# Slots 4 and 5 by scalar compares, a square on ScalarE instead of GpSimd, and new written orders, in a graph kernel of a GCN and a PNA layer

## The chip, the cores and the metric

The kernel runs on one core of one Trainium2 chip. The time is device time in microseconds, the median of the runs of one program; lower is better. Five engines take part: TensorE (PE, with its weight loads as PEld), VectorE (DVE), ScalarE (ACT), GpSimd (POOL) and SyncE (SP, which issues the loads).

## The reference, cut to what matters

There are 32 graphs (B) of 256 nodes, each node with 64 features, and one dense weighted adjacency `adj` per graph, with some nine neighbours a node.

```python
h = relu(adj @ (x @ W0 + b0)); h = relu(adj @ (h @ W1 + b1)); h = relu(adj @ (h @ W2 + b2))
x = layernorm(x + (h @ Wout + bout) * nodemask)
h_mod[n, m] = concat(x[n], x[m]) @ W_pre + b_pre          # u[n] + v[m]
deg  = adj.sum(-1)
mean = sum_m(adj * h_mod) / max(deg, 1)
std  = sqrt(relu(sum_m(adj * h_mod**2) / max(deg, 1) - mean**2) + eps)
mx, mn = max and min of h_mod over m with adj > 0
m    = concat(mean, mx, mn, std)
m_all = concat(m, m * log(deg+1)/4.86, m * 4.86/log(deg+1))
x = layernorm(x + concat(x, m_all) @ W_post + b_post)
```

## The kernel before, in words

One graph after the other goes through some forty steps; each step is a small function of the graph's number `b`, which waits on semaphores, issues a few instructions on one engine and increments semaphores. The order of the steps on each engine is written out by hand as three functions of a turn `t`: `opening(t)` for the first four turns, `turn(t)` for the long middle part, `closing(t)` for the last ones. `every_turn` (line 338) runs them for t from -1 on. A call such as `uv(t - 2)` means that in turn t this engine works on the graph that came in two turns earlier, so up to seven graphs are in flight. Nothing is scheduled by a program: an engine takes its list in order, and whoever is late holds up what is behind it on its own list. SP loads the adjacency and the features of a graph ahead of its turn.

The steps in the order in which a graph meets them:

- TensorE turns the adjacency over (`turn_adj`, L486), ScalarE copies it (`copy_adjT`), VectorE makes a 0/1 mask (`get_mask`, L1365), TensorE counts with it (`count` and `rank`) and the three GCN layers follow (`agg0`, `h1`, `msg_1` L515, `agg1` L524, `msg_2` L531, `agg2`, `out_mm` L548), each closed by a ReLU or copy on ScalarE or a bias on VectorE.
- VectorE's `count`, `select_keys`, `find_places` and `make_perm` (L1437) order the nodes by their number of neighbours; `turn_perm` (L591) turns that permutation, `number` (L606) and `copy_code` give every node's neighbours a rank.
- After the first layernorm, `turn_x1` (L619), ScalarE's `copy_x1T` (L1016) and `uv` (L632) make u and v; `high_part` and GpSimd's `low` split v into two f16 parts.
- Maximum and minimum: for each of 14 neighbour ranks ("slots", of CAPS nodes each) VectorE writes a one-hot matrix in f16. Slots 0 to 3 come from `make_onehots` (L1498, a compare with one scalar per slot), the others from `match_onehots` (L1512, a compare with a table `numbers`, one group of GROUPS at a time). TensorE's `slots` (L667, L668) picks the neighbours' values with them into PSUM, and VectorE's `take_best` (L1524) reduces each unit (0 to 6) to its maximum.
- Mean and variance: `sum_neighbours` (L645) on TensorE, `scale_q` (L1055) and others on ScalarE; on GpSimd `square_q1` (L1927, then L1930) makes the square of the first moment and subtracts it.
- `best_rest` (L1562), `turn_best`, `turn_ms` (L700), `finish` (L715, L716), GpSimd's `combine`, VectorE's second layernorm statistics and ScalarE's `norm2` and the store end the graph. Every second turn ScalarE loads two activation tables (for the logarithm of `log_deg` and for the root of `std`).

The weights of the PNA layer arrive by eight loads that SP issues in the first turn, among them Wst and Wmx; `scale_weights` on VectorE (L1340 to L1346) waits for all eight:

```python
dve.wait_ge(w_loaded, 16 * N_W)
v.tensor_scalar(Wuv[0:D + 1, 0:2, :], Wuv[0:D + 1, 0:2, :], SCALE, None, ALU.mult).then_inc(wscaled, 1)
v.tensor_tensor(Wuv[0:D, 2, :], Wuv[0:D, 2, :], ident[0:D, 0:D], ALU.add).then_inc(wx_ready, 1)
dve.wait_ge(wscaled, 1)
v.tensor_tensor(Wsq[:, :], Wuv[0:D, 1, :], Wuv[0:D, 1, :], ALU.mult).then_inc(wsq_ready, 1)
```

and TensorE's `sum_squares` (L469), once in the program, waits for Wsq. `split_bout` (L1325 to L1335) prepares the bias of `out_mm`. `keep_busy` (L439) puts matmuls without a use into TensorE's list in the opening and at the end.

Of the kernel before, what the change touches and what calls it, by code (L numbers as in the profile page):

```python
# [6 lines left out]
def gcn_pna_program(nc, x, adj, nodemask, W0, b0, W1, b1, W2, b2, Wout, bout,  # L7
# [15 lines left out]
    GROUPS = ((4, 5), (5, 6), (6, 8), (8, 14))  # L23
# [24 lines left out]
    with ctx:  # L48
# [384 lines left out]
        def _(pe):  # L433
# [285 lines left out]
            def opening(t):  # L719
                if live(t - 2):  # L720
                    out_mm(t - 2, 1)
                if live(t - 1):
                    turn_perm(t - 1)
# [4 lines left out]
                if first(t - 2):  # L728
                    turn_shift()
                if live(t - 3):  # L730
                    sum_neighbours(t - 3)
                if live(t - 1):
                    number(t - 1)
                    agg1(t - 1)
                if live(t - 3):
                    slots(t - 3, 0)
                    slots(t - 3, 1)
                if live(t):
                    agg0(t)
                if live(t - 3):  # L740
                    slots(t - 3, 2)
                if live(t - 1):
                    msg_2(t - 1)
                if live(t):
                    count(t)
                    rank(t)
                    if first(t):
                        keep_busy(2, pS[0])
# [4 lines left out]
                if live(t - 3):  # L753
                    slots(t - 3, 3)
                    slots(t - 3, 4)
                if live(t):
                    h1(t)
                if live(t - 1):
                    agg2(t - 1)
                if live(t):  # L760
                    sum_places(t)
                    if first(t):
                        keep_busy(4, pS[0])
                if live(t - 2):
                    uv(t - 2)
                if first(t - 1):
                    sum_squares()
                if live(t):
                    msg_1(t)
                if live(t - 1):  # L770
                    out_mm(t - 1, 0)

            def turn(t):
                if live(t - 2):
                    out_mm(t - 2, 1)
                if live(t - 1):
                    turn_perm(t - 1)
                if live(t - 4):
                    slots(t - 4, 5)
                    slots(t - 4, 6)  # L780
                if live(t - 3):
                    sum_neighbours(t - 3)
                if live(t):
                    turn_adj(t)
                if live(t - 1):
                    number(t - 1)
                    agg1(t - 1)
                if live(t - 4):
                    turn_best(t - 4)
                if live(t - 3):  # L790
                    slots(t - 3, 0)
                    slots(t - 3, 1)
                if live(t):
                    agg0(t)
                    rank(t)
                if live(t - 1):
                    msg_2(t - 1)
                if live(t):
                    count(t)
                if live(t - 4):  # L800
                    turn_ms(t - 4)
                if live(t - 2):
                    turn_x1(t - 2)
# [9 lines left out]
                if live(t - 3):  # L813
                    slots(t - 3, 3)
                if live(t - 4):
                    finish(t - 4)
                if live(t - 1):
                    out_mm(t - 1, 0)
                if live(t - 3):
                    slots(t - 3, 4)  # L820
                if live(t):
                    msg_1(t)

            def closing(t):
                if live(t - 2):
                    out_mm(t - 2, 1)
                if live(t - 4):
                    if t - 4 == B - 1:
                        keep_busy(2, pG1)
                    slots(t - 4, 5)  # L830
                if live(t - 1):
                    turn_perm(t - 1)
                if live(t - 4):
                    if t - 4 == B - 1:
                        keep_busy(2, pG1)
                    slots(t - 4, 6)
                if live(t):
                    turn_adj(t)
                if live(t - 3):
                    sum_neighbours(t - 3)  # L840
                if live(t - 1):
                    number(t - 1)
                    agg1(t - 1)
# [1204 lines left out]
```

## Time and profile before

| | us |
|---|---|
| median of 3 runs | 440.37 |
| lowest and highest of them | 439.84, 440.48 |
| the profiled execution, its time | 439.93 |
| the profiled execution, its span | 438.1 |

The span runs from the first to the last instruction of the trace; the 1.83 us between span and time lie around it. The page of the profile gives the share of busy time of each engine over the span: PE 97%, PEld 88%, DVE 92%, ACT 81%, POOL 53%. A turn begins, in what follows, where TensorE starts the first `turn_adj` matmul of a graph (L486): at 9.73, 16.25, 22.95 and 34.51 us for the second to the fifth graph, and then every 12.84 us up to 355.51 (25 turns).

### The profile page before, as it was taken

How to read it: one execution, taken by the hardware profiler on the slowest of the kernel's cores; microseconds unless marked ns; L12 is line 12 of the kernel's file. 1: busy time of each engine (PE TensorE's matmuls, PEld its weight loads, DVE VectorE, ACT ScalarE, POOL GpSimd, SP SyncE). 2: the span in 40 equal slices, each digit the busy share in tenths (PEclk: the TensorE clock that was granted, in tenths of full speed). 3: DMA queues.
4: the chain of work that ended last, by engine and by line, in shares of the span. 5: the costliest groups of instructions: out<-in, count | busy, mean ns of one | idle time of the engine just before them, and what ended most of it. 6: DMA issues, size and time to landing. Idle time of an engine off the chain costs nothing. (4 is left out here: it accounts for less than half of the span.)

```text
span 438.1 us, 14473 instructions
## 1 busy us (share of the span) xinstructions
PE 423.8 (97%) x4028; PEld 385.0 (88%) x4028; DVE 403.2 (92%) x1679; ACT 355.9 (81%) x1140; POOL 234.4 (53%) x549
## 2 busy tenths in 40 slices
PE   8999999999999999999999999999999999999881
PEld 6899999999999999999999999999999999998661
DVE  4799999999999999999999999999999999999950
ACT  3668789798888979888897988889798888979672
POOL 4056556555555565655456554655655465656631
PEclk9999999999999999999999999999999999999997
DMA  4211111011111101111110111111011110000000
GB/s 125 79 32 33 32 33 36 17 31 38 37 37 33 37 15 32 38 38 38 31 39 14 32 37 38 40 31 32 20 31 39 39 38 8 7 9 8 9 7 23
DMA packets 28249, 14.20 MB, mean 32 GB/s; under 512 B 19333, under 2 KB 28166, under 8 KB 28166
## 3 DMA queue, kind: packets, MB, share of 16 engines
q1 hardware_dynamic: 18630, 10.80, 8.9%
q10 hardware_dynamic: 9536, 2.42, 2.3%
q8 instruction: 37, 0.61, 0.6%
q14 instruction: 46, 0.38, 0.3%
HBM read 11.12 MB, written 2.10 MB: 30 GB/s over the span
## 5 line engine op out<-in xcount | busy, mean ns | idle before, releaser
L1524 DVE TENSOR_REDUCE best<-pS 128x32 f32<-128x256 f32 (+10 forms) x352 | 152.2, 469 | 4.3 <-PE pS L668 4.2
L667 PE MATMUL pS<-onehot,vhi 128*128 128x252 f16 (+8 forms) x704 | 112.8, 233 | 0.8 <-DVE best L1524 0.7
L668 PE MATMUL pS<-onehot,vlo 128*128 128x252 f16 (+8 forms) x704 | 112.6, 232 | 0.0
L667 PEld LDWEIGHTS pS<-onehot,vhi 128*128 128x128 f16 x704 | 66.5, 97 | 4.4 <-DVE best L1524 1.8
L668 PEld LDWEIGHTS pS<-onehot,vlo 128*128 128x128 f16 x704 | 66.2, 97 | 3.7
L1512 DVE TENSOR_TENSOR onehot<-code,numbers 128x480 f16<-128x480 f16 (+2 forms) x128 | 56.5, 457 | 0.0
L1913 POOL TENSOR_TENSOR ratio<-deg,rdeg 128x2 f32<-128x2 f32 x32 | 6.7, 208 | 58.7 <-DVE rdeg L1543 58.7
L1886 POOL TENSOR_TENSOR vfull<-vv,shift 128x128 f32<-128x128 f32 x32 | 14.6, 456 | 41.7 <-ACT vv L1024 25.0
L645 PE MATMUL pU<-vv,adjT 128*128 128x129 f32 x256 | 35.8, 282 | 0.0
L524 PE MATMUL pG<-adjT,msg 128*128 128x256 f32 x128 | 34.7, 393 | 0.0
L715 PE MATMUL pC<-Wst,msmx 128*128 128x192 f32 x128 | 33.6, 345 | 0.9 <-ACT msmx L1090 0.9
L1498 DVE TENSOR_SCALAR onehot<-code 128x512 f16<-128x512 f16 x128 | 34.4, 308 | 0.0
L1956 POOL TENSOR_TENSOR za<-scaled 128x128 f32<-128x128 f32 x32 | 14.6, 455 | 35.9 <-ACT scaled L1102 35.9
L539 PE MATMUL pG<-adjT,msg 128*128 128x256 f32 x128 | 33.1, 381 | 0.0
L499 PE MATMUL pG<-adjT,xa 128*65 128x256 f32 x128 | 32.8, 378 | 0.3 <-ACT adjT L956 0.3
L716 PE MATMUL pC<-Wmx,msmx 128*128 128x192 f32 x128 | 31.2, 326 | 0.0
L645 PEld LDWEIGHTS pU<-vv,adjT 128*128 128x128 f32 x256 | 31.0, 191 | 0.0
L1938 POOL TENSOR_TENSOR ms<-ru,q 128x128 f32<-128x128 f32 x32 | 14.9, 464 | 26.9 <-ACT ru L1063 26.9
L1950 POOL TENSOR_TENSOR var<-su,vb 128x128 f32<-128x128 f32 x32 | 21.6, 674 | 9.2 <-ACT su L1071 5.7
L632 PE MATMUL pU<-Wuv,x1T 65*128 65x192 f32 x128 | 26.4, 328 | 0.0
L1016 ACT ACTIVATE x1T<-pU 65x256 f32<-65x256 f32 x32 | 12.2, 380 | 16.8 <-PE pU L619 15.6
L1123 ACT ACTIVATE zo<-z,nb,rs 128x64 f32<-128x64 f32 x64 | 25.2, 458 | 0.4 <-DVE nb L1488 0.4
(176 smaller groups left out, 1373.3 us busy)
## 6 DMA issues: line engine op xcount, KB each, us to landing
adjn<-in_adj_dram SPq DMA_DIRECT2D x32, 256.0 KB, 2.7
xa<-in_x_dram SPq DMA_DIRECT2D x32, 64.0 KB, 2.0
out_dram<-zo ACTq DMA_DIRECT2D x32, 64.0 KB, 1.7
bias<-in_L_gnn_b_dram ACTq DMA_DIRECT2D x2, 64.0 KB, 3.3
Wst<-in_L_gnn_W_post_dram SPq DMA_DIRECT2D x2, 48.0 KB
Wmx<-in_L_gnn_W_post_dram SPq DMA_DIRECT2D x2, 48.0 KB
W1s<-in_L_gnn_W_dram ACTq DMA_DIRECT2D x1, 64.0 KB, 2.8
W2s<-in_L_gnn_W_dram ACTq DMA_DIRECT2D x1, 64.0 KB, 3.3
```

The lines of the kernel that those rows point to most:

```text
L499: ins = mm(pG1[0:D + 1, 0:N], xa[:, xat, mh, :], adjT[:, at, mh, :], start=(mh == 0), stop=(mh == 1))
L524: ins = mm(pG2[:, 0:N], msg1[:, mh, :], adjT[:, at, mh, :], start=(mh == 0), stop=(mh == 1))
L539: ins = mm(pG2[:, 0:N], msg2[:, mh, :], adjT[:, at, mh, :], start=(mh == 0), stop=(mh == 1))
L632: ins = mm(pU_uv[:, nh, :], x1T[:, xt, nh * P:(nh + 1) * P], Wuv[:, :, :].rearrange("k a b -> k (a b)"), start=True, stop=True)
L645: ins = mm(pU_s[:, nh, :], adjT[:, at, mh, nh * P:(nh + 1) * P], vv[:, mh, :], start=(mh == 0), stop=(mh == 1))
L667: mm(dst, vhi[:, par, h, :], oh, start=True, stop=False)
L668: ins = mm(dst, vlo[:, par, h, :], oh, start=False, stop=True)
L715: mm(pC_y[:, nh, :], msmx[:, 0, n], Wst[:, :, :].rearrange("k a b -> k (a b)"), start=True, stop=False)
L716: ins = mm(pC_y[:, nh, :], msmx[:, 1, n], Wmx[:, :, :].rearrange("k a b -> k (a b)"), start=False, stop=True)
L1498: v.tensor_scalar(onehot[:, par, k, :, :, 0:c], code[:, cat, :, :].rearrange("p h (k c) -> p h k c", k=NH)[:, :, :, 0:c], float(RANK0 + k ...
L1512: v.tensor_tensor(dst, codes.to_broadcast([P, z - a, NH * NH, c]), numbers[group][:, :, :, :], ALU.is_equal)\
L1524: v.tensor_reduce(best1[:, par, :, c0:c1], pS[bank_of(b, u)][:, at:at + w].rearrange("p (k n c) -> p n c k", n=NH, c=c1 - c0), AX, ALU.max ...
```

## The change

It does four things.

1. GROUPS loses its first two entries, so `match_onehots` makes slots 6 to 13 in two calls, and `make_onehots` now also makes slots 4 and 5 (112 and 88 nodes, 448 and 352 elements a partition).
2. The square of the first moment is made on ScalarE by an activation; the subtraction stays on GpSimd under the name `spread_q1`.
3. The three written orders of TensorE, ScalarE, VectorE and GpSimd are replaced by others. SP's list stays as it was.
4. In the opening, `scale_weights` and `sum_squares` run in turn 0 instead of turn 1, `turn_shift` in turn 1 instead of turn 2; `turn_perm` and both `out_mm` halves come at the end of their graph's own turn and not in the next.

```diff
-    GROUPS = ((4, 5), (5, 6), (6, 8), (8, 14))
+    GROUPS = ((6, 8), (8, 14))
...
+            def square_q1(b):
+
+                act.wait_ge(q_ready, 2 * b + 2)
+                act.wait_ge(vb_ready, past(b))
+                af(q1sq[:, :, :], q[:, :, 0:D], ACT.Square).then_inc(q1sq_ready, 1)
...
-            def square_q1(b):
+            def spread_q1(b):
 
                 pool.wait_ge(q_ready, 2 * b + 2)
-                g.tensor_tensor(q1sq[:, :, :], q[:, :, 0:D], q[:, :, 0:D], ALU.mult).then_inc(q1sq_ready, 1)
                 pool.wait_ge(q1sq_ready, b + 1)
                 pool.wait_ge(var0_ready, past(b))
                 g.tensor_tensor(vb[:, :, :], q[:, :, D:2 * D], q1sq[:, :, :], ALU.subtract).then_inc(vb_ready, 1)
...
             def opening(t):
...
+                if live(t):
+                    msg_1(t)
+                    turn_perm(t)
+                if first(t):
+                    sum_squares()
...
-                if first(t - 1):
-                    sum_squares()
                 if live(t):
                     msg_1(t)
...
+                if first(t):
+                    scale_weights()
...
-                if first(t - 1):
-                    scale_weights()
```

**TensorE, the end of turn 0 and the start of turn 1.** Before:

```order
L439 MATMUL pS<-idle 128x256 x4
L515 MATMUL pG<-W1s,hT 128x128 x2
L591 MATMUL pR<-ident,perm 128x128 x2
L486 MATMUL pT<-ident,adjn 128x128 x4
L606 MATMUL pC<-perm,coden 128x128 x4
L524 MATMUL pG<-adjT,msg 128x256 x2
```

With the change:

```order
L439 MATMUL pS<-idle 128x256 x2
L515 MATMUL pG<-W1s,hT 128x128 x2
L591 MATMUL pR<-ident,perm 128x128 x2
L469 MATMUL pU<-Wsq,ones 128x64
L486 MATMUL pT<-ident,adjn 128x128 x4
L606 MATMUL pC<-perm,coden 128x128 x4
L524 MATMUL pG<-adjT,msg 128x256 x2
```

`sum_squares` (L469) now stands between the last matmul of turn 0 and the first of turn 1; before, it stood at the end of turn 1.

**VectorE, the end of turn 0.** Before (the list goes on with L1340, the first of `scale_weights`):

```order
L1437 TENSOR_SCALAR perm<-places,pos 128x128 x2
L1373 TENSOR_TENSOR msg<-pG,bias 128x256
L1325 CAST bpart<-boutb 96x64
L1327 TENSOR_TENSOR brest<-boutb,bpart 96x64
...
L1335 CAST boutp<-brest 1x64
L1408 TENSOR_SCALAR isoneg<-key 128x2
L1365 TENSOR_SCALAR maskT<-adjT 128x512
L1340 TENSOR_SCALAR Wuv<-Wuv 65x128
```

With the change (lines are numbered 11 higher here):

```order
L1448 TENSOR_SCALAR perm<-places,pos 128x128 x2
L1384 TENSOR_TENSOR msg<-pG,bias 128x256
L1362 COPY nmask<-pC 128x64
L1351 TENSOR_SCALAR Wuv<-Wuv 65x128
L1352 TENSOR_TENSOR Wuv<-Wuv,ident 64x64
L1354 TENSOR_TENSOR Wsq<-Wuv 64x64
...
L1336 CAST bpart<-boutb 96x64
...
L1346 CAST boutp<-brest 1x64
L1376 TENSOR_SCALAR maskT<-adjT 128x512
```

`scale_weights` has gone ahead of `split_bout` and of the second graph's mask.

**TensorE, turn 32, from the turned x to u and v** (L619 turns x, ScalarE copies it, L632 uses the copy). Before:

```order
L619 MATMUL pU<-ident,x 128x128 x2
L539 MATMUL pG<-adjT,msg 128x256 x2
L667 MATMUL pS<-onehot,vhi 128x252
L668 MATMUL pS<-onehot,vlo 128x252
L667 MATMUL pS<-onehot,vhi 128x252
L668 MATMUL pS<-onehot,vlo 128x252
L632 MATMUL pU<-Wuv,x1T 128x192 x2
```

With the change:

```order
L619 MATMUL pU<-ident,x 128x128 x2
L606 MATMUL pC<-perm,coden 128x128 x4
L531 MATMUL pG<-W2s,hT 128x128 x2
L632 MATMUL pU<-Wuv,x1T 128x192 x2
```

Between the turning and the use there is now less of TensorE's own work. On ScalarE the table load of `log_deg` stands ahead of that copy in this turn, before and with the change.

## Rows read from the trace of the kernel before

**Rows 1.** Two middle turns: length, busy us and instructions by engine, clock, DMA share, GB/s.
```profile
201.43:214.27 12.84, 12.84 (x126) 11.83 (x125) 12.52 (x52) 10.13 (x36) 7.28 (x17) 1.00 0.12 34
214.27:227.11 12.84, 12.84 (x126) 11.83 (x125) 12.58 (x54) 11.87 (x36) 6.88 (x18) 1.00 0.12 33
```

**Rows 2.** What TensorE waited for, whole span: us in total, times, longest.
```profile
PE pC L700 <- DVE bestlo L1562: 1.4, 3, 0.5
PE pC L715 <- ACT msmx L1090: 0.9, 2, 0.6
PE pS L667 <- DVE best L1524: 0.7, 2, 0.4
```

**Rows 3.** Windows of the second turn and of the last turns, columns as in rows 1.
```profile
9.73:16.25 6.52, 6.47 (x53) 5.33 (x51) 5.10 (x26) 3.83 (x10) 0.00 (x0) 1.00 0.33 100
...
393.15:403.87 10.72, 10.69 (x103) 9.38 (x100) 10.22 (x42) 8.99 (x32) 6.85 (x17) 1.00 0.04 8
403.87:413.78 9.91, 8.21 (x82) 6.58 (x78) 9.86 (x37) 8.20 (x28) 7.21 (x17) 1.00 0.04 9
413.78:429.18 15.40, 13.27 (x122) 10.81 (x119) 8.44 (x36) 9.87 (x28) 5.64 (x14) 1.00 0.04 10
```

**Rows 4.** Timeline of TensorE, opening: start, length, then the instruction.
```profile
9.62 0.28 PE L591 MATMUL pR<-ident,perm 128*128 128x128 f16 x2
9.73 0.60 PE L486 MATMUL pT<-ident,adjn 128*128 128x128 f32 x4
...
14.74 0.43 PE L469 MATMUL pU<-Wsq,ones 64*128 64x64 f32 x2
15.11 0.71 PE L515 MATMUL pG<-W1s,hT 128*128 128x128 f32 x4
```

**Rows 5.** Timeline of VectorE, opening.
```profile
9.07 0.41 DVE L1437 TENSOR_SCALAR perm<-places,pos 128x128 f16<-128x128 f16 x2
...
9.82 0.42 DVE L1373 TENSOR_TENSOR msg<-pG,bias 128x256 f32<-128x256 f32 x1 [0.34 <-PE pG L515]
...
12.02 0.22 DVE L1340 TENSOR_SCALAR Wuv<-Wuv 65x128 f32<-65x128 f32 x1
...
12.30 0.21 DVE L1343 TENSOR_TENSOR Wsq<-Wuv 64x64 f32<-64x64 f32 x1
```

**Rows 6.** Timeline of SP's queue: the issue of the last two weight loads.
```profile
7.92 1.26 SPq L390 DMA_DIRECT2D Wmx<-in_L_gnn_W_post_dram  x2
```

**Rows 7.** The page's DMA issues: KB each, median us from issue to landing.
```profile
xa<-in_x_dram SPq DMA_DIRECT2D x32, 64.0 KB, 2.0
```

**Rows 8.** Timeline of TensorE, a middle turn: one form in two places.
```profile
209.71 0.56 PE L715 MATMUL pC<-Wst,msmx 128*128 128x192 f32 x2
...
210.43 0.49 PE L715 MATMUL pC<-Wst,msmx 128*128 128x192 f32 x2
```

**Rows 9.** Lines of VectorE, forms apart: count, busy us, mean ns, idle before.
```profile
L1498 DVE TENSOR_SCALAR onehot<-code 128x512 f16<-128x512 f16 x128 | 34.4, 308 | 0.0
...
L1512 DVE TENSOR_TENSOR onehot<-code,numbers 128x352 f16<-128x352 f16 x32 | 18.1, 565 | 0.0
L1512 DVE TENSOR_TENSOR onehot<-code,numbers 128x448 f16<-128x448 f16 x32 | 15.2, 473 | 0.0
```

**Rows 10.** Lines of GpSimd: the square.
```profile
L1927 POOL TENSOR_TENSOR q1sq<-q 128x128 f32<-128x128 f32 x32 | 12.9, 404 | 9.1 <-ACT q L1055 9.1
```

**Rows 11.** Lines of ScalarE: the activation nearest to the new square.
```profile
L1078 ACT ACTIVATE var<-var 128x128 f32<-128x128 f32 x32 | 10.7, 334 | 0.0
```

**Rows 12.** Timeline of VectorE: pairs of scalar compares, middle and late.
```profile
205.60 0.48 DVE L1498 TENSOR_SCALAR onehot<-code 128x512 f16<-128x512 f16 x2
...
410.29 0.95 DVE L1498 TENSOR_SCALAR onehot<-code 128x512 f16<-128x512 f16 x2
411.17 0.53 DVE L1512 TENSOR_TENSOR onehot<-code,numbers 128x352 f16<-128x352 f16 x1
```

**Rows 13.** Timeline of ScalarE, turn 32: table load and the copy behind it.
```profile
397.52 1.28 ACT L1045 ACT_TABLE_LOAD   x1
398.93 0.36 ACT L1016 ACTIVATE x1T<-pU 65x256 f32<-65x256 f32 x1
```

**Rows 14.** Windows of four us after the last matmul, columns as in rows 1.
```profile
432.00:436.00 4.00, 0.00 (x0) 0.00 (x0) 0.84 (x7) 1.07 (x3) 0.00 (x0) 0.50 0.18 41
```

More of the change, by code:

```diff
@@ L719, in opening @@
             def opening(t):
[L720 to L723, printed above, removed]
+                if live(t - 3):
+                    sum_neighbours(t - 3)
                 if live(t):
@@ L888, in closing @@
                     slots(t - 3, 4)
-                if live(t):
-                    msg_1(t)
-                if live(t - 1):
-                    out_mm(t - 1, 0)
+                    if t - 3 == B - 1:
+                        keep_busy(2, pG1)
+                    slots(t - 3, 5)
             def sum_over():
@@ new lines, in turn, with closing @@
+                if live(t - 4):
+                    inverse_sd2(t - 4)
+                if live(t + 1):
+                    get_mask(t + 1)
+                if live(t - 4):
+                    shift2(t - 4)
+            def closing(t):
+                if live(t - 2):
+                    match_onehots(t - 2, 0)
+                    mark_isolated(t - 2)
+                if live(t - 4):
+                    best_rest(t - 4)
+                if live(t - 3):
+                    take_best(t - 3, 0)
+                if live(t - 1):
+                    add_bias2(t - 1)
+                if live(t):
+                    count(t)
+                if live(t - 3):
+                    take_best(t - 3, 1)
+                if live(t):
+                    select_keys(t)
+                if live(t - 2):
+                    make_onehots(t - 2, [2, 3])
+                if live(t):
+                    find_places(t)
+                    make_perm(t)
+                if live(t - 2):
+                    make_onehots(t - 2, [0, 1])
+                    make_onehots(t - 2, [4, 5])
+                if live(t - 3) and (t - 3) % 2 == 1:
+                    log_floor(t - 3, 2, slice(0, 2))
+                if live(t):
+                    add_bias1(t)
+                if live(t - 3):
+                    take_best(t - 3, 2)
+                if live(t - 3) and (t - 3) % 2 == 1:
+                    attenuate(t - 3, 2, slice(0, 2))
+                if live(t - 3):
+                    take_best(t - 3, 3)
+                if live(t - 1):
+                    add_x(t - 1)
+                if live(t - 3):
+                    take_best(t - 3, 4)
+                if live(t - 1):
+                    stats1(t - 1)
@@ L1995, in closing @@
[L1995 to L2009 removed]
+                    shifted(t - 3)
@@ new lines, in turn @@
+            def turn(t):
+                if live(t - 6):
+                    combine(t - 6)
+                if live(t - 4):
+                    low(t - 4)
+                    ratios(t - 4)
+                    mean_of(t - 4)
+                    signed_u(t - 4)
+                    spread_q1(t - 4)
+                if live(t - 4) and (t - 4) % 2 == 1:
+                    scalers(t - 4, 2, slice(0, 2))
+                if live(t - 4):
+                    variance(t - 4)
+                if live(t - 3):
+                    shifted(t - 3)
@@ new lines, in closing @@
+            def closing(t):
+                if live(t - 6):
+                    combine(t - 6)
+                if live(t - 4):
+                    low(t - 4)
+                    signed_u(t - 4)
+                    ratios(t - 4)
+                    mean_of(t - 4)
+                if live(t - 4) and (t - 4) % 2 == 1:
+                    scalers(t - 4, 2, slice(0, 2))
+                if live(t - 3):
+                    shifted(t - 3)
+                if live(t - 4):
+                    spread_q1(t - 4)
+                    variance(t - 4)
```

587 lines of the change are left out of this document (251 added, 336 removed).

## The prediction

> **What bounds the kernel now.** I read the windows of the middle turns first [rows 1]. A turn takes 12.84 us, and TensorE is busy for all 12.84 of them, in the turn with two table loads on ScalarE (11.87 us busy) as in the one without (10.13). VectorE, with 12.5 busy, looks as full, but its busy time counts overlapping starts and ends of neighbouring instructions; the list of what TensorE waited for decides. It is short [rows 2]: three waits for `best_rest`, two for the moments' copy and two for `take_best`, 3.0 us in the three rows, and none of them falls between 40 and 380 us. So in the middle nothing that VectorE or GpSimd saves reaches the end, unless TensorE's own list gets shorter. The windows of the ends come third [rows 3]. The second turn is full of TensorE's work too (6.47 of 6.52 us). Late it is otherwise: the turn from 403.87 us has 8.21 us of TensorE in 9.91, with VectorE busy for 9.86, and the one from 413.78 has 13.27 in 15.40. There VectorE's savings can count.
>
> TensorE's work is the same before and after: the same matmuls, the same number of `keep_busy` fillers. What can change is where it waits, and how one matmul's weights hide behind another.
>
> **The opening.** The step moved to a worse place is `sum_squares`. Before, it stood at 14.74 and waited for nothing. Now it stands behind `turn_perm(0)`, which ended at about 9.73, where turn 1 starts [rows 4], and needs Wsq, which needs all eight weight loads. SP issues the last two between 7.92 and 9.18 [rows 6], so the second goes out at about 8.55. A 64 KB load of that queue lands 2.0 us after its issue [rows 7]; these are 48 KB with others ahead of them, I take 2.3, so 10.85. Bounds: 10.55 by the 2.0, and 12.02, since VectorE started `scale_weights` there straight behind its own work [rows 5]. VectorE is free by about 10.4 (the bias of `msg_1` begins at 9.82 and takes 0.42 [rows 5], then `copy_nmask`), so the weights end its wait. From L1340's start to the end of Wsq it is 12.30 + 0.21 - 12.02 = 0.49; a handover from VectorE to TensorE is 9.62 - (9.07 + 0.41) = 0.14 [rows 4, 5]; `sum_squares` takes 15.11 - 14.74 = 0.37 [rows 4]. Turn 1 starts at 10.85 + 0.49 + 0.14 + 0.37 = 11.85 instead of 9.73: 2.12 later, of which 0.37 is work that turn 1 no longer has. **+1.75**, bounds +1.45 and +2.92. Turn 1 was full, so nothing absorbs it.
>
> Behind `scale_weights` VectorE's list holds `split_bout` and `get_mask(1)`. Between the starts of L1340 and the next bias VectorE took 1.1 us, `split_bout` between 10.16 and 11.61 about 1.45, the mask 0.4: the mask is there at some 13.8, and `count(1)`, some 2.45 us of matmuls into turn 1, wants it at 14.3. Covered by 0.5 us. For smaller hitches of turns 1 to 3 (`select_keys` now sits right behind, weights of one more f32 matmul show) I add **+0.3**, from 0 to 0.6.
>
> **The middle.** A full-width f32 matmul right behind a short f16 one shows a part of its weight load: the same L715 takes 0.56 behind a short `slots` matmul and 0.49 behind long ones [rows 8], 0.07 more. The written order decides how often this happens. I went through one turn of either order, predecessor by predecessor: such gaps add up to about 0.31 us before and 0.33 now, since L715 now stands behind a longer matmul, but L515 and one half of `out_mm` right behind a short bias matmul. +0.014 in 26 turns is **+0.36**. One pair miscounted would be 0.07 x 26 = 1.8 us either way; I take a fifth of that, plus or minus 0.4, as the bound.
>
> On the other engines: VectorE gives up two table compares, 0.473 + 0.565, for two scalar compares that are shorter than the 512-element one of 0.308 [rows 9]: at least 1.04 - 0.62 = 0.42 us a turn. GpSimd gives up 0.40 [rows 10]. ScalarE gains a square, which I price by its nearest kin, an activation of the same shape, at 0.33 [rows 11]: 11.87 + 0.33 = 12.2 in the table-load turns, under 12.84. All of this lies beside TensorE and is costed at nothing. What hides it is TensorE's 12.84; if a result came late, TensorE would show it. I followed the tightest: `low`'s vlo before the first `slots`, the mask before `count`, the adjT copy behind two table loads before `agg0`, the last `take_best` before `turn_best`; each keeps 0.5 us or more. On GpSimd, `vb` now waits for ScalarE's square, and behind it stands `variance`, wanted nearly a turn later. SP's list does not change.
>
> A pair of scalar compares takes 0.48 us in one place and 0.95 in another [rows 12], so something does hold VectorE back at times. The Trainium skill, "SBUF — State Buffer", section "Who interferes with whom", says that a VectorE instruction in a two-port mode, such as `tensor_scalar` can enter, and a GpSimd instruction exclude one another for a whole instruction, and so does one with two SBUF inputs against a GpSimd read. This speaks against half the change: by it the new scalar compares can lose as much as the old table compares; the sum would then keep the middle at +0.36 and drop the gain of the closing turns below, which gives 443.2.
>
> **The closing turns.** Turn 33, from 403.87, is VectorE's. It had both compares; their change saves 0.43 at least, and GpSimd's 0.40 less can spare VectorE as much again: **-0.85**, from 0 to -1.7, which is all that TensorE waits there (9.91 - 8.21). In turn 32 `uv` needs a copy that ScalarE makes behind a table load of 1.28 us [rows 13]; fewer matmuls now lie between, 0.7 instead of 1.4 us by the opening's durations: **+0.5**, from 0 to 1.28. Turns 30 and 31: three more exposed weight loads, **+0.25**. From 413.78 on TensorE waits 15.40 - 13.27 = 2.13 us, and the chain is one graph's own, which the change shortens by a compare here and there: **-0.3**, from -1.5 to +0.5. Together **-0.4**, bounds -3.0 and +2.0.
>
> **Sum.** +1.75 + 0.3 + 0.36 - 0.4 = +2.0. The profiled execution took 439.93, 0.44 under the median of 440.37; on the median the forecast is **442.4 us**, on the profiled execution 441.9.
>
> **The rivals.**
> - *The closing pays for the opening* (the other side). The last turns wait some 4 us on VectorE and on chains of one graph [rows 3]; if the cheaper compares and freed GpSimd take the bound of -3.0, with the weights landing at 10.55 and no hitch in turns 1 to 3, it is +1.45 + 0.36 - 3.0 = -1.2, 439.2; with the weights at 10.85, -0.9. For it: VectorE's 9.86 of 9.91. Against it: table loads and one-graph chains do not shrink by it. It decides from a closing gain of 2.1 us on.
> - *A wait in the middle.* One engine comes too late in each table-load turn, ScalarE's 12.2 being the nearest: 0.3 us in 13 turns is +3.9 on top of a closing gain of nothing, 446.7; 446.3 with the closing gain kept. Against it: slacks of 0.5 us and more.
> - *The clock.* TensorE idles from about 9.9 to 11.5 us. The granted clock was 0.50, the 1.2 GHz level, after its last matmul [rows 14], and 1.00, the 2.4 GHz level, in all windows with short waits [rows 3]. If it fell for one turn of 6.5 us, up to 6.5 more; I take 4, so 446.4. The Trainium skill, "TensorE: Matmul & The Clock Gate", section "HAM oscillation — how this bites in real kernels", has idle gaps end the fast clock; the waits of 1.7 and 2.1 us in the late turns, at a clock of 1.00, show no such end.
> - *The compares gain nothing* (the change not doing what it says): closing gain from turn 33 gone, 443.2, inside the forecast's range.
>
> **How the numbers follow.** A difference of 0.2%, 0.88 us, can be told from none: faster is below 439.5, slower above 441.25. The forecast has 0.57; its own range, from the bounds of opening and closing taken not all at once, is 440.8 to 444.4, with 0.06 of it under 441.25. The first rival has 0.27: 0.15 faster, 0.12 no change. The wait in the middle has 0.11, the clock 0.05, both slower. So faster 0.15, same 0.18, slower 0.67. From 439.2 to 446.0 leaves out about 0.1 on each side.
>
> **What would show it.** Right: turn 1 starting at 11.5 to 12.2 us, with L469 waiting for Wsq; middle turns of 12.84 to 12.87 us without waits of TensorE; scalar compares of 448 and 352 elements at 0.25 to 0.30 us. Wrong: turn 1 starting before 11, a middle turn that is shorter or longer by over 0.05 us, TensorE waiting in the turns with table loads, or less than 2 us of waits left after 393 us.

## The result, and the profile after

| | before | with the change |
|---|---|---|
| median of 4 runs, us | 440.17 | 444.03 |
| lowest and highest | 439.84, 440.48 | 443.78, 444.21 |
| profiled execution: time, span | 439.93, 438.1 | 444.06, 442.3 |
| last matmul ends, us of the span | 429.18 | 432.69 |

The ratio is 1.0087, with a 95% interval from 1.007 to 1.0105: slower by 3.1 to 4.6 us. The forecast was 442.4, within 439.2 to 446.0. So the sign was right and the size about half: the medians differ by 3.9 us, and the span of the profiled executions by 4.2, where the sum had +2.0.

The middle did not change. These are the windows of two middle turns of the changed kernel, columns as in [rows 1]:

```profile
203.41:216.25 12.84, 12.84 (x126) 11.78 (x125) 12.45 (x53) 10.92 (x37) 6.46 (x16) 1.00 0.13 33
216.25:229.09 12.84, 12.84 (x126) 11.78 (x125) 11.83 (x51) 11.39 (x38) 6.56 (x17) 1.00 0.11 33
```

12.84 us a turn, TensorE busy for all of it, as before. The page's first lines show what the change saved beside it: VectorE was busy for 403.2 us, GpSimd for 234.4 before.

```profile
PE 424.3 (96%) x4028; PEld 384.7 (87%) x4028; DVE 391.2 (88%) x1679; ACT 360.7 (82%) x1172; POOL 212.9 (48%) x515
```

12 us of VectorE and 21.5 of GpSimd went, and no turn is shorter for it. From turn 4 (36.49 us) to turn 29 (357.49) it takes 321.00 us, and before, from 34.51 to 355.51, 321.00 too. What the change cost lies at both ends, and the list of TensorE's waits names most of it; it answers to [rows 2], whose three rows made 3.0 us:

```profile
PE pR L683 <- DVE best L1535: 2.0, 3, 0.8
PE pC L700 <- DVE bestlo L1573: 1.6, 2, 0.9
PE pU L632 <- ACT x1T L1012: 1.1, 2, 0.7
...
PE pC L463 <- DMA maskrows<-in_nodemask_dram: 1.0, 1, 1.0
PE pU L469 <- DVE Wsq L1354: 0.9, 1, 0.9
```

The third and the last two are new. TensorE's waits behind the start of turn 29, all rows of the two lists taken, sum to 5.2 us, and to 3.8 before: +1.2 at L683, +1.1 at L632 and +0.2 at L700, less 0.6 at L715 and 0.5 at L667. The timeline of TensorE over the end of turn 0 shows the last two in place (start, length, instruction, and in brackets the idle time before it):

```profile
8.21 0.28 PE L463 MATMUL pC<-ident,maskrows 64*128 64x64 f32 x1 [0.97 <-DMA maskrows<-in_nodemask_dram]
...
10.32 0.28 PE L591 MATMUL pR<-ident,perm 128*128 128x128 f16 x2
11.53 0.43 PE L469 MATMUL pU<-Wsq,ones 64*128 64x64 f32 x2 [0.93 <-DVE Wsq L1354]
11.89 0.66 PE L486 MATMUL pT<-ident,adjn 128*128 128x128 f32 x4
```

and VectorE's timeline beside it shows what the second wait is for:

```profile
10.52 0.42 DVE L1384 TENSOR_TENSOR msg<-pG,bias 128x256 f32<-128x256 f32 x1 [0.47 <-PE pG L515]
10.87 0.21 DVE L1362 COPY nmask<-pC 128x64 f32<-128x64 f32 x1
10.99 0.21 DVE L1351 TENSOR_SCALAR Wuv<-Wuv 65x128 f32<-65x128 f32 x1
```

L1351 starts `scale_weights` straight behind its predecessor, with no idle time: in this execution VectorE was late itself, because `turn_mask` (L463) had held up TensorE and with it L515 and the bias. It stood ahead of `h1` before, too, but behind `rank` (L571) and two fillers, which took TensorE from 7.09 to 7.63 us there and now come later. But it was hardly later than the weights. The trace has their last landing at 10.83 us, 0.16 us ahead of L1351. Six of the kernels below have the same order in the opening. In their traces L1351 starts 0.02 to 0.03 us behind that landing, in three of them after an idle time that the timeline shows; here is that of the run with the flag behind `best_rest`:

```profile
10.92 0.22 DVE L1351 TENSOR_SCALAR Wuv<-Wuv 65x128 f32<-65x128 f32 x1 [0.25 <-DMA Wmx<-in_L_gnn_W_post_dram]
```

In all seven traces the weights land between 10.81 and 10.92 us and turn 1 starts between 11.74 and 11.89, whether TensorE waited 0.23 us for the mask's rows or 1.17. So the landing of the weights sets the start of turn 1, and the wait for the mask is hidden ahead of it.

The 4.2 us of the span, counted at three points:
- **Opening: +2.4.** Turn 4 starts 1.98 us later, and the matmuls of slots unit 6 (0.41 us in the changed kernel, at 36.93), which stood ahead of that point before, now stand behind it. In four traces of the old order turn 1 starts between 9.73 and 10.25 us, in this one at 9.73, so this loss is known to some 0.5 us.
- **Middle: 0.0.**
- **Closing: +1.1.** The last matmul ends 3.51 us later; 2.4 of that is the opening's.
- **Behind the last matmul: +0.7**, 9.61 instead of 8.92 us.

### The profile page after: what moved, and what is told of

It reads as the page before. It is cut to its first block and busy times, and to the rows that moved or that the text cites. A ratio compares the mean times of both kernels' runs of the same rounds, so it can differ in the third digit from the quotient of the medians.

```text
span 442.3 us, 14471 instructions
## 1 busy us (share of the span) xinstructions
PE 424.3 (96%) x4028; PEld 384.7 (87%) x4028; DVE 391.2 (88%) x1679; ACT 360.7 (82%) x1172; POOL 212.9 (48%) x515
## 5 line engine op out<-in xcount | busy, mean ns | idle before, releaser
L1535 DVE TENSOR_REDUCE best<-pS 128x32 f32<-128x256 f32 (+10 forms) x352 | 156.0, 475 | 5.1 <-PE pS L668 4.6
L668 PE MATMUL pS<-onehot,vlo 128*128 128x252 f16 (+8 forms) x704 | 114.4, 232 | 0.0
L667 PE MATMUL pS<-onehot,vhi 128*128 128x252 f16 (+8 forms) x704 | 113.5, 233 | 0.2 <-issue 0.2
L668 PEld LDWEIGHTS pS<-onehot,vlo 128*128 128x128 f16 x704 | 65.6, 97 | 7.6
L667 PEld LDWEIGHTS pS<-onehot,vhi 128*128 128x128 f16 x704 | 65.9, 97 | 3.3 <-issue 0.4
L1509 DVE TENSOR_SCALAR onehot<-code 128x512 f16<-128x512 f16 (+1 forms) x192 | 63.8, 377 | 0.0
L645 PE MATMUL pU<-vv,adjT 128*128 128x129 f32 x256 | 35.2, 280 | 0.0
L499 PE MATMUL pG<-adjT,xa 128*65 128x256 f32 x128 | 32.8, 378 | 0.1
L715 PE MATMUL pC<-Wst,msmx 128*128 128x192 f32 x128 | 31.9, 331 | 0.4 <-ACT msmx L1092 0.3
L645 PEld LDWEIGHTS pU<-vv,adjT 128*128 128x128 f32 x256 | 31.1, 191 | 0.1
L1523 DVE TENSOR_TENSOR onehot<-code,numbers 128x480 f16<-128x480 f16 x64 | 30.6, 478 | 0.3 <-PE pS L668 0.3
L1892 POOL TENSOR_TENSOR vfull<-vv,shift 128x128 f32<-128x128 f32 x32 | 16.6, 519 | 28.1 <-issue 18.6
L1101 ACT ACTIVATE scaled<-pC 128x128 f32<-128x128 f32 x32 | 8.9, 277 | 24.4 <-PE pC L716 22.9
L632 PE MATMUL pU<-Wuv,x1T 65*128 65x192 f32 x128 | 26.4, 328 | 1.1 <-ACT x1T L1012 1.1
L632 PEld LDWEIGHTS pU<-Wuv,x1T 65*128 65x128 f32 x128 | 22.3, 190 | 3.0 <-ACT x1T L1012 1.6
L539 PEld LDWEIGHTS pG<-adjT,msg 128*128 128x128 f32 x128 | 21.9, 190 | 2.0
```

What stands on the lines that cost most here:

```text
L499: ins = mm(pG1[0:D + 1, 0:N], xa[:, xat, mh, :], adjT[:, at, mh, :], start=(mh == 0), stop=(mh == 1))
L539: ins = mm(pG2[:, 0:N], msg2[:, mh, :], adjT[:, at, mh, :], start=(mh == 0), stop=(mh == 1))
L632: ins = mm(pU_uv[:, nh, :], x1T[:, xt, nh * P:(nh + 1) * P], Wuv[:, :, :].rearrange("k a b -> k (a b)"), start=True, stop=True)
L645: ins = mm(pU_s[:, nh, :], adjT[:, at, mh, nh * P:(nh + 1) * P], vv[:, mh, :], start=(mh == 0), stop=(mh == 1))
L667: mm(dst, vhi[:, par, h, :], oh, start=True, stop=False)
L668: ins = mm(dst, vlo[:, par, h, :], oh, start=False, stop=True)
```

## Experiments

Each kernel was run with executions of the kernel before on the same chip; "span" is that of its profiled execution.

### Two parts of the change alone, in the old orders

Kernel before, only the groups and with them `make_onehots` for slots 4 and 5 where `match_onehots` stood:

```diff
-    GROUPS = ((4, 5), (5, 6), (6, 8), (8, 14))
+    GROUPS = ((6, 8), (8, 14))
...
-                    match_onehots(t - 2, 1)
+                    make_onehots(t - 2, [5])
...
-                    match_onehots(t - 2, 0)
+                    make_onehots(t - 2, [4])
```

> The kernel before with only the groups changed: slots 4 and 5 by scalar compares, every order as it was. Theory (TensorE bounds the middle, so VectorE's savings count only in the last turns): middle turns stay at 12.84 us although VectorE loses 10 us or more of its 403 us busy; the end gains 0 to 0.9 us, so 439.3 to 440.2 us. Rival (the compares themselves cost the time that the change lost): 442 us or more.

Measured: 439.80 us against 440.07, ratio 0.9994 (0.9984 to 1.0003). Windows of a middle turn:

```profile
201.91:214.74 12.83, 12.83 (x126) 11.82 (x125) 12.40 (x52) 10.14 (x36) 7.10 (x17) 1.00 0.14 33
```

The turn stays at 12.84 (12.83 by rounding), so the theory holds. But VectorE lost 3 us of its 403.2 (400.1 on the page), not 10, and the closing gained 0.1 us: the last matmul ended 0.31 us later than before in an execution whose turn 29 started 0.44 us later. Its lines say in part why it was so little. In the old places the new compares take longer than I had priced them, 26.6 us together where the table compares had 33.3 [rows 9]:

```profile
L1498 DVE TENSOR_SCALAR onehot<-code 128x352 f16<-128x352 f16 x32 | 15.2, 475 | 0.0
L1498 DVE TENSOR_SCALAR onehot<-code 128x448 f16<-128x448 f16 x32 | 11.4, 356 | 0.0
```

Kernel before, only the square moved (the new `square_q1` on ScalarE behind `scale_u`, GpSimd keeping the subtraction):

```diff
                     scale_u(t - 3)
+                    square_q1(t - 3)
```

> The kernel before with only the square moved from GpSimd to ScalarE, every order else as it was. Theory: covered in the middle, 12.84 us a turn; in the late turns ScalarE's list is 0.3 us longer and GpSimd's 0.4 shorter, so -0.3 to +0.3: 439.9 to 440.5 us. Rival (ScalarE's turns with two table loads run over): middle turns over 12.84 us, 442 us or more.

Measured: 440.41 us against 440.07, ratio 1.0006 (0.9997 to 1.0016). The middle turn that holds both table loads has ScalarE at 12.04 us, and still takes 12.84:

```profile
214.64:227.48 12.84, 12.84 (x126) 11.83 (x125) 12.49 (x54) 12.04 (x37) 6.32 (x17) 1.00 0.12 33
```

Covered, as the theory said.

### The orders alone

The changed kernel with slots 4 and 5 by the table again and the square on GpSimd again, but all its orders (the two edits above turned round).

> The changed kernel with both cheaper forms taken back: slots 4 and 5 by the table and the square on GpSimd, but all of the new orders. Theory (the orders alone are the loss; the compares and the square are covered in the middle and worth under 0.5 us at the end): middle turns 12.84 us, 443.8 to 445.0 us. Rival (the new orders were fitted to the cheaper VectorE, which is then late in the middle turns): middle turns over 12.87 us, 446 us or more.

Measured: 444.86 us against 440.20, ratio 1.011 (1.0094 to 1.0126), middle turns 12.84 but for a single one of 12.97. So the loss sits in the new orders, the opening included, and the two cheaper forms are not what costs. One finding against the kernel's own idea: VectorE was busy for 401.1 us, so the new orders with the old compares save it 2 us, the new compares in the old orders save 3, and both together 12. The lines of the changed kernel show how that is shared out:

```profile
L1509 DVE TENSOR_SCALAR onehot<-code 128x512 f16<-128x512 f16 x128 | 50.2, 435 | 0.0
...
L1509 DVE TENSOR_SCALAR onehot<-code 128x448 f16<-128x448 f16 x32 | 8.8, 274 | 0.0
L1509 DVE TENSOR_SCALAR onehot<-code 128x352 f16<-128x352 f16 x32 | 7.8, 245 | 0.0
```

The two new compares fell to 274 and 245 ns, while the four large ones rose from 308 [rows 9] to 435 ns.

### The opening

First attempt, on the changed kernel, the lines added (each is taken out where it stood), on TensorE, VectorE and ScalarE:

```diff
                         keep_busy(2, pS[0])
+                if first(t):
+                    turn_mask()
...
                     agg2(t - 1)
+                if first(t - 1):
+                    sum_squares()
...
                     turn_perm(t)
+                if first(t - 1):
+                    turn_shift()
...
                     find_places(t)
+                if first(t - 1):
+                    scale_weights()
...
                     copy_ranks(t)
+                if first(t - 1):
+                    get_shift()
```

> The changed kernel with the opening's early steps put back: the scaling of the weights and the sum of squares in turn 1, the node mask's turning at the end of turn 0. Theory (TensorE waits at the end of turn 0 for the mask's rows and for the weights, and nothing takes that back later): turn 1 starts at 10.0 us or before instead of 11.89, turn 4 is 1.4 to 2.2 us earlier than 36.49, and the time falls to 441.8 to 442.6 us. Rival (turns 1 to 3 have waits of their own behind it, so that the loss only moves): turn 4 at 36.0 us or later, time 443.5 us or more.

Measured: 443.43 us against 440.07, ratio 1.007 (1.0053 to 1.0087). Turn 1 began at 10.14 us, but turn 2 at 17.58 and turn 4 at 35.96: of the 1.75 us gained, 0.5 was left. Apart from the 0.37 of `sum_squares` itself, turn 1 lost some 0.2 at L606, whose weight load waited 0.33 us for the late `copy_nmask`, and some 0.5 at `turn_shift`. The theory's times were missed, and the rival's bounds just not reached; between the two this decided nothing, since both waits were of my own making. Second attempt, with `get_shift` as in the first:

```diff
                     if first(t):
                         keep_busy(4, pS[0])
+                if first(t):
+                    turn_mask()
...
                     agg2(t - 1)
+                if first(t - 1):
+                    sum_squares()
...
                     out_mm(t - 1, 1)
+                if first(t - 1):
+                    turn_shift()
...
                     find_places(t)
+                if first(t):
+                    copy_nmask()
+                if first(t - 1):
+                    scale_weights()
```

> The changed kernel with the opening put back more carefully than in the run before it: the node mask turned behind the fillers and copied early on VectorE, the sum of squares in turn 1 behind the third aggregation, the shift turned behind the output matmuls. Theory (the opening's loss is the wait for the weights and the mask's rows at the end of turn 0, and the 0.9 us that the first attempt lost again in turn 1 were its own two badly placed steps): turn 1 starts at 10.2 us or before, turn 4 at 35.0 to 35.5 instead of 36.49, time 442.5 to 443.0 us. Rival (turn 1 takes back what turn 0 gains, whatever the placing): turn 4 at 35.9 us or later.

Measured: turn 1 at 10.18 us, turn 4 at 35.15, the last matmul ending at 431.35, each 1.3 to 1.7 us ahead of the changed kernel. TensorE's timeline:

```profile
9.90 0.28 PE L591 MATMUL pR<-ident,perm 128*128 128x128 f16 x2
10.18 0.63 PE L486 MATMUL pT<-ident,adjn 128*128 128x128 f32 x4
15.02 0.43 PE L469 MATMUL pU<-Wsq,ones 64*128 64x64 f32 x2
```

No wait stands at L486 or at L469. The theory holds for the opening; 1.34 of its 2.4 us went with the early steps. Of the rest, 0.45 lies ahead of turn 1: with `turn_mask` out of the way `h1` (L507) waits 0.48 us for ScalarE's copy, where the kernel before had `rank`, two fillers and `turn_mask` in between. The median did not follow: 443.76 us against 440.04 (442.45 to 444.25, ratio 1.0082, 1.0061 to 1.0104). In the profiled execution, 443.28, 0.6 us went behind the last matmul, for which see "Behind the last matmul". Of the slower executions (444.23 and 444.25) there is no trace, but the record gives every execution's mean granted clock: 0.989 for these two, 0.993 and 0.994 for those at 443.28 and 442.45. Three traces below show a stretch at the 1.2 GHz level in the closing turns, worth some 1.6 us; their means are 0.990 and 0.991, those of the traces without it 0.992 to 0.996. So where the clock stayed up the opening's repair gave 0.75 and 1.6 us, and in the two slower executions the clock took it back.

### The closing turns

Three edits, each on the changed kernel's closing turns alone. ScalarE's logarithm moved:

```diff
-                if live(t - 3) and (t - 3) % 2 == 1:
-                    log_deg(t - 3, 2, slice(0, 2))
                 if live(t - 2):
                     copy_x1T(t - 2)
                 if live(t - 1):
                     copy_code(t - 1)
+                if live(t - 3) and (t - 3) % 2 == 1:
+                    log_deg(t - 3, 2, slice(0, 2))
```

> The changed kernel with, in the closing turns alone, ScalarE's logarithm (and its table load of 1.28 us) behind the copy of the turned x and the copy of the codes. Theory (the term of the prediction: the matmuls of u and v wait in turn 32 for the copy behind the table load): TensorE's wait at 399.8 us, 0.7 to 0.95 us, goes, and the last matmul is 0.5 to 0.95 us earlier: 443.0 to 443.5 us. Rival (VectorE sets the length of turns 32 and 33, so TensorE waits the same somewhere later): 0.2 us or less.

Measured: last matmul at 431.63, 1.06 us earlier, of which 0.32 lay in the opening of that execution (turn 4 at 36.16), so 0.7 from the edit; 443.26 us against 440.04 (1.0087, 1.0066 to 1.0107). The waits for the copy of x, two and 1.1 us in the changed kernel:

```profile
PE pU L632 <- ACT x1T L1012: 0.5, 1, 0.5
```

The wait in turn 32 is gone and did not come back elsewhere: the theory holds.

The output matmuls moved ahead of `finish`:

```diff
-                if live(t - 4):
-                    if t - 4 == B - 1:
-                        keep_busy(7, pG1)
-                    finish(t - 4)
                 if live(t - 1):
                     out_mm(t - 1, 0)
                     out_mm(t - 1, 1)
+                if live(t - 4):
+                    if t - 4 == B - 1:
+                        keep_busy(7, pG1)
+                    finish(t - 4)
```

> The changed kernel with, in the closing turns alone, the output matmuls of the GCN ahead of the last matmuls of the graph three turns older. Theory (VectorE idles 0.86 us at 405.2 us for the output matmul, with the reductions that TensorE waits for at 408 us behind it in its list): that idle time falls under 0.2 us, TensorE's wait for the best values at 408 us falls from 1.0 to 0.3 us or less, last matmul 0.5 to 0.9 us earlier, 443.1 to 443.5 us. Rival (the older graph's chain, now 0.5 us later, ends last): no change within 0.2 us.

Measured: last matmul at 433.89, 1.2 us later; 445.21 us against 440.04 (1.0116, 1.0099 to 1.0132). Both theories miss. The wait for the best values stayed at 0.8 us a time, so `out_mm` does not cause it; where the 1.2 us went was only partly seen (0.4 of them ahead of L499 at 385 us, with no releaser that the trace shows). The two traces show what the wait is. First the kernel before:

```profile
403.83 0.20 PE L668 MATMUL pS<-onehot,vlo 128*128 128x88 f16 x1
403.87 1.12 PE L645 MATMUL pU<-vv,adjT 128*128 128x129 f32 x8
405.42 0.44 PE L683 MATMUL pR<-ident,best 128*128 128x128 f32 x2 [0.43 <-DVE best L1524]
```

Then the changed kernel:

```profile
406.73 1.05 PE L645 MATMUL pU<-vv,adjT 128*128 128x129 f32 x8
...
408.00 0.20 PE L668 MATMUL pS<-onehot,vlo 128*128 128x88 f16 x1
409.00 0.44 PE L683 MATMUL pR<-ident,best 128*128 128x128 f32 x2 [0.80 <-DVE best L1535]
```

L668 writes the last unit, VectorE's `take_best` takes 0.69 us for it, and L683 needs that. Before, `sum_neighbours` (L645) stood between and kept TensorE at work for 0.96 us behind the unit's end; the new order has it in front of the unit. In the last turns that makes 2.0 us of waits, in three times, where the list of before has

```profile
PE pR L683 <- DVE best L1524: 0.8, 2, 0.4
```

That putting L645 back would cure it was not tried, so this cause is read from the two traces and not shown by a run.

The second layernorm's chain moved:

```diff
                     best_rest(t - 4)
+                if live(t - 5) and t > CLOSE:
+                    moments2(t - 5)
+                    inverse_sd2(t - 5)
+                    shift2(t - 5)
...
-                if live(t - 4):
-                    moments2(t - 4)
...
-                if live(t - 4):
-                    inverse_sd2(t - 4)
-                    shift2(t - 4)
```

and on ScalarE `sd_2(t - 5)` behind `copy_best(t - 4)`.

> The changed kernel with, in the closing turns alone, the second layernorm's chain on VectorE put back behind the rest of the best values (one turn later), and on ScalarE the copy of the best values ahead of that layernorm's root. Theory (that chain, with a round trip to ScalarE in it, stands ahead of what TensorE waits for at the end): TensorE's wait for the low part of the best values in turns 34 and 35, 1.6 us in two waits, falls to 0.5 us or less, last matmul 0.9 to 1.3 us earlier, time 442.6 to 443.2 us. Rival (one chain of one graph's own steps sets the end, whatever stands between): under 0.3 us earlier.

Measured: last matmul at 436.18, 3.5 us later; 446.82 us against 440.04 (1.0142, 1.0122 to 1.0162). Its waits:

```profile
PE pU L632 <- ACT x1T L1012: 3.1, 2, 1.9
...
PE pC L700 <- DVE bestlo L1573: 0.5, 1, 0.5
```

The wait that I aimed at fell from 1.6 to 0.5 us, as expected, but the copy of x on ScalarE now stands behind a root that waits for VectorE, and that wait grew from 1.1 to 3.1. Behind the longest of them the clock fell. Windows, the clock being the third number from the right:

```profile
400.00:404.00 4.00, 2.06 (x16) 1.62 (x15) 3.39 (x13) 3.00 (x8) 0.83 (x2) 0.93 0.08 18
404.00:407.00 3.00, 3.00 (x20) 2.33 (x19) 0.77 (x2) 1.85 (x7) 0.69 (x3) 0.53 0.00 0
407.00:410.00 3.00, 3.00 (x30) 2.94 (x27) 1.74 (x6) 2.48 (x13) 1.96 (x5) 1.00 0.01 3
```

In the second window TensorE ran almost throughout at the 1.2 GHz level, 20 instructions in 3 us where the next 3 us hold 30. The fastest execution, 445.15 us, has a mean clock of 0.995, the three others of 0.991 and 0.992: so some 1.7 us of the 2.8 over the changed kernel are the clock's, and the rest is left for the longer waits. Neither the theory's earlier end nor the rival's came.

### Behind the last matmul

```diff
-            every_turn(opening, turn, closing, {B + 2: find_excess, B + 4: copy_flag})
+            every_turn(opening, turn, closing, {B + 2: find_excess, B + 3: copy_flag})
```

> The changed kernel with the copy of the flag one turn earlier on VectorE. Theory (the last store lands late, 3.46 us after its issue and not 2.64, because the flag came so late that the fetching of code behind it falls together with that store): the last matmul ends where it did in the changed kernel, 432.7 us, and the span falls from 442.3 to 441.3 to 441.7 us. Rival (the landing of the store has nothing to do with the flag): span 442.2 to 442.4 us.

Measured: 443.39 us against 440.07 (1.0072, 1.0055 to 1.0088), three executions at 443.28 to 443.47, whose spans of 441.6 and 441.7 us are the theory's, and the profiled one at 444.96, span 443.2. In that one the clock fell to 0.66 between 420 and 425 us, behind a wait of TensorE that the changed kernel has as well, which moved the end of the matmuls by 1.6 us; the others are read against 444.03. The store is plain in the trace: the page's issue line over the last stretch, with the time from issue to landing at the end, gives 3.4 us for the changed kernel, 2.6 for the one before, and here

```profile
out_dram<-zo ACTq DMA_DIRECT2D x1, 64.0 KB, 1.6
```

The flag at a place where VectorE waits for nothing, behind `best_rest` of the last graph:

```diff
                     best_rest(t - 4)
+                    if t - 4 == B - 1:
+                        copy_flag()
```

> The changed kernel with the flag's copy behind the rest of the best values of the last graph, so some 8 us before the last store and where VectorE waits for nothing. Theory (flag and last store as in the run of the flag before, without its wait): the last store lands under 2 us after its issue, span 441.3 to 441.9 us, time 443.1 to 443.6 us. Rival (the program's end follows the store by a fixed time): 443.8 us or more.

Measured: 443.26 us against 440.20 (1.0073, 1.0059 to 1.0087), span 441.5, the last store again 1.6 us to landing. From the issue of that store to the end of the span it is 441.5 - 437.49 = 4.0 us, and 442.3 - 437.57 = 4.7 in the changed kernel: 0.7 us, the whole excess of the tail. The new order put the second layernorm's last steps ahead of the flag. The flag and the last store before:

```profile
432.14 0.13 DVE L1799 CAST flag<-pT 1x1 int32<-1x1 f32 x1
434.07 0.38 ACTq L1131 DMA_DIRECT2D out_dram<-zo  x1
```

and with the change:

```profile
436.65 0.14 DVE L1805 CAST flag<-pT 1x1 int32<-1x1 f32 x1
437.57 0.38 ACTq L1133 DMA_DIRECT2D out_dram<-zo  x1
```

Every engine reads the flag and branches on it. The fourteen traces of this case fall into three groups by the time from the flag to the store. At 0.92 us (six traces, the changed kernel's among them) the store lands after 3.4 to 4.0 us and the tail, from the last matmul to the end, is 9.6 to 10.2 us. At 1.93 us (the old order, and the run that moved the layernorm's chain) it lands after 2.2 to 2.8 us, and at some 9 us, the early flag, after 1.6; in both groups the tail is 8.9 to 9.1 us. The packets show what stands in the way. In the six traces a packet of 16 KB on an instruction queue, so a fetch of code, starts 1.15 to 1.18 us behind the store's issue and ends at 2.27 to 3.05, and 16 of the store's 272 packets start only behind its end. With the early flag that fetch is over by 0.30 us, and the last packet of the store ends at 1.29.

### All repairs together, and the best of before

The changed kernel with the opening's second attempt, the logarithm's place, the flag behind `best_rest`, ScalarE's `sd_2` behind `copy_best`, and the layernorm's chain moved late only:

```diff
                     best_rest(t - 4)
+                if live(t - 5) and t > B + 2:
+                    moments2(t - 5)
+                    inverse_sd2(t - 5)
+                    shift2(t - 5)
...
-                if live(t - 4):
+                if live(t - 4) and t < B + 2:
                     moments2(t - 4)
```

> The changed kernel with all repairs: the opening as in the second attempt, the logarithm behind the copy of the turned x, the flag early, and, from turn 34 on only, the second layernorm's chain behind the rest of the best values. Theory (each part is where the time went, and they add up: 1.3 + 0.7 + 0.7 and 0.8 for the last): last matmul at 429.5 to 430.5 us, 439.9 to 441.0 us. Rival (the gains overlap, since TensorE, VectorE and ScalarE wait on one another in the last turns): 441.5 us or more.

Measured: 443.12 us against 440.20 (441.52 to 444.07, ratio 1.0062, 1.0042 to 1.0083). The rival's bound was met, but not by its reason. The opening's and the logarithm's gains are there (turn 4 at 34.99 us; the copy of x no longer waits in turn 32), the chain's move gave nothing (1.6 us of waits at L700, the longest 1.10, where the changed kernel has 1.6 and 0.90), and then the clock fell:

```profile
417.00:420.00 3.00, 1.75 (x16) 1.40 (x17) 2.31 (x11) 2.53 (x6) 1.31 (x5) 0.81 0.10 22
420.00:423.00 3.00, 3.00 (x27) 2.46 (x26) 0.91 (x4) 1.88 (x6) 1.77 (x6) 0.62 0.00 0
```

One execution took 441.52 us. Its mean clock is 0.994, that of the three others 0.990, so the clock held in it, and there the repairs gave 2.5 us together, which ends 0.5 us above the theory's range.

And the kernel before with the groups of the first experiment and the flag behind `best_rest`, by the two diffs above.

> The kernel before with its own orders, slots 4 and 5 by scalar compares, and the flag's copy behind the rest of the best values of the last graph. Theory (the compares are worth 0.3 us at the end and the early flag 0.6 to 0.9, in a kernel that has no loss in the opening): 438.9 to 439.4 us, faster than both kernels. Rival (in this order the flag was early enough): 439.7 us or more.

Measured: 440.02 us against 440.20, ratio 0.9996 (0.9982 to 1.001). The store landed in 1.6 us here too, but the span did not shorten: behind VectorE's last branch, at 434.8 us, its next instruction comes at 437.8, and no engine gets there later. In the kernel before the same gap ran from 435.0 to 437.8, so the landing was not alone in setting the end, and the rival is right. No version beat the kernel before by more than its measurement can tell.

## Why the prediction came out as it did

**What held.** TensorE bounds the middle; 12 us of VectorE's and 21.5 of GpSimd's work bought nothing there, and ScalarE's square was covered. The loss begins where it was placed, at `sum_squares` between turns 0 and 1; turn 1 was forecast for 11.85 and started at 11.89 us. The new compares took 274 and 245 ns, forecast 250 to 300.

**The opening, +1.75 and +0.3, measured +2.4.** The mechanism was right, and the start of turn 1 is not luck: the last weights were forecast to land at 10.85 us and landed at 10.81 to 10.92 in seven traces, and in six of these VectorE starts right behind them, as the step "the weights end its wait" has it. In the profiled execution of the changed kernel it came 0.16 us later. What the sum left out is `turn_mask`, from ahead of which `rank` and two fillers have gone; it waits for the landing of the mask's rows (0.97 us at 8.21), but that wait lies ahead of the weights' and costs next to nothing beside it. The rest of turns 1 to 3 came to 0.6, the upper bound, and was not taken apart.

**The middle, +0.36, measured 0.0.** The rows that show a part of a weight load are real [rows 8], but what the new order adds and takes away of such pairs came out even: 321.00 us for 25 turns in either kernel. The bound of 0.4 held.

**The closing, -0.4, measured +1.1.** This is the step that failed. "Turn 33 is VectorE's" priced what VectorE saves (-0.85), and the compares alone gave 0.1 in the old order. It did not price what the new order takes from between a producer and its user. I did so in one place, `uv` behind the copy of x (+0.5 in turn 32, where it measured 0.67 and its repair gave 0.7), and not for `sum_neighbours` in front of the last unit, where the waits for `take_best` grew from 0.8 to 2.0 us. Of the waits of before only 1.1 us went, 0.5 at L667 and 0.6 at L715.

**The tail, not in the sum, measured +0.7.** The change moved the last layernorm's steps ahead of `copy_flag`, whose own line is untouched. I followed every engine to its last matmul and the store, not to the flag.

**The rivals.** The closing did not pay for the opening; it added to it. No wait came in the middle. The clock did not fall in the opening, with waits of 0.97 and 0.93 us, nor anywhere in the changed kernel's own trace, but it fell in three traces of the experiments, behind waits in the closing turns. That much agrees with the Trainium skill, "TensorE: Matmul & The Clock Gate", section "HAM oscillation — how this bites in real kernels", which lets idle gaps of TensorE end the fast clock. The prediction set against it "the waits of 1.7 and 2.1 us" at a clock of 1.00; those were sums over a turn, and the longest single wait in [rows 2] is 0.6 us, so they spoke against this rival less than I took them to.

## What to carry to other kernels

Where one engine is full for the whole of a steady turn, taking work from the others changes the ends alone, so read a new order at its first and last turns, pair by pair: what used to stand between a producer and the instruction that waits for it. A step that reads what a transfer brings becomes a wait when the work ahead of it is moved away, and what it costs depends on what is waited for behind it. And follow the program to its very last instruction: a flag, a branch or a store that nobody edited can be pushed back by what now stands ahead of it.

## What the runs showed that I had not expected

- The same scalar compare of 352 elements took 475 ns in the old order and 245 in the new, the one of 512 took 308 and 435. The slow ones have a GpSimd instruction running at the same time. Of the 128 compares of 512 elements, those beside no GpSimd instruction took 280 ns on average in the kernel before (55 of them) and 285 in the changed one (8), none over 289; the others took 329 and 445. Of the 32 of 352 elements, 30 run beside one in the old order (490 ns; the two others 241), and one in the new. The Trainium skill, "SBUF — State Buffer", section "Who interferes with whom", says that such a compare and a GpSimd instruction can exclude one another; these times agree with it. It is the place that counts and not GpSimd's total: with the square alone moved, GpSimd's busy time fell from 234.4 to 215.4 us and VectorE's stayed, 403.9 for 403.2. So the cheaper compares saved VectorE 3 us in the old orders, and 12 with the new orders and the moved square.
- The landing of one 64 KB store took 1.6 to 4.0 us in different kernels, by whether a fetch of code, which comes with the flag's branches, falls together with it.
- The same wait of some 0.9 us in the closing turns left the clock at 1.00 in the changed kernel's trace and was followed by 0.66 in that of the flag one turn earlier, at 1.6 us a time. By the mean clocks on record (0.991 or less) this happened in 10 of the 40 executions of kernels with the new closing turns and in none of the 57 with the old ones: beside its cost, a wait there carries a risk.
